# The last five tiles enter the slot table by one-hot products on TensorE

**Profiler page.** How to read it: one execution, slowest core, us unless ns; L and a number is a source line. 1 busy time by engine, 2 the same in 40 slices (tenths; PEclk the granted TensorE clock), 3 DMA queues, 4 the chain that set the end, 5 groups by cost and what they waited for, 6 DMA issues and landing times.

```text
span 1021.6 us, 15087 instructions
## 1 busy us (share of the span) xinstructions
PE 955.1 (93%) x4578; PEld 759.6 (74%) x4578; DVE 672.6 (66%) x1214; ACT 509.8 (50%) x1025; POOL 485.3 (48%) x575
## 2 busy tenths in 40 slices
PE   5999999999999999978789999899999999999785
PEld 4888878888888888766578777677777677778573
DVE  5987777969697877854336665556665566644575
ACT  4533434344353534432336666556566465653776
POOL 3002355555556555674643454445454445431665
PEclk9999999999999999978899999999999899999998
DMA  5343434424343416273237999999999999968973
GB/s 171 104 144 104 127 86 116 138 87 128 124 117 104 129 55 196 69 277 95 65 116 221 289 320 300 316 304 306 321 298 318 282 306 301 316 143 283 394 291 124
DMA packets 113599, 203.94 MB, mean 200 GB/s; under 512 B 19440, under 2 KB 55280, under 8 KB 112496
## 3 DMA queue, kind: packets, MB, share of 16 engines
q1 hardware_dynamic: 92032, 159.87, 48.0%
q0 software_dynamic: 20480, 35.77, 15.6%
q10 hardware_dynamic: 1008, 7.34, 1.9%
HBM read 143.03 MB, written 59.90 MB: 199 GB/s over the span
## 4 chain that ended last, share of the span: by engine, by line
PE 28%; DMA 14%; issue 6%; ACT 4%; POOL 3%; DVE 3%; another core or an unknown queue 1%; POOLq 0%; ACTq 0%; DVEq 0%
PE bank L1479 26%; DMA acc_rows<-eo,table_sb 10%; DMA xg<-x_rows,table_sb 4%; PE bank L1696 2%; ACT wgu_hi L830 1%; POOL fin_rstd L1464 1%; DVE x1t_lo L1061 1%; DVE fin L1079 1%; PE bank L1733 1%; ACT eo L836 1%; POOL fin_mean L1456 1%; POOL acc_rows L1430 0%; POOL fin_rstd L1462 0%; PE bank L1567 0%
## 5 line engine op out<-in xcount | busy, mean ns | idle before, releaser
L1385 POOL DMA_INDIRECT slot_table<-tokens,slot_of x192 | 206.2, 1074 | 131.7 <-DVE slot_of L1044 72.3
L1430 POOL DMA_INDIRECT acc_rows<-eo,table_sb x64 | 111.5, 1742 | 184.4 <-ACT eo L836 145.8
L1479 PE MATMUL bank<-x_hi,wqkv_hi 128*128 128x512 f32 x384 | 154.2, 401 | 10.3 <-DVE wqkv_lo L922 10.3
L1479 PE MATMUL bank<-x_hi,wqkv_lo 128*128 128x512 f32 x384 | 151.1, 393 | 0.0
L1479 PE MATMUL bank<-x_lo,wqkv_hi 128*128 128x512 f32 x384 | 151.0, 393 | 0.0
L1261 DVE TENSOR_TENSOR wgu_lo<-wgu,wgu_hi 128x1536 fp32r<-128x1536 f32 x64 | 112.4, 1758 | 43.8 <-ACT wgu_hi L830 42.4
L1479 PE MATMUL bank<-wdn,hid_et 96*128 96x512 f32 x256 | 122.3, 600 | 0.8 <-ACT hid_et L873 0.8
L830 ACT CAST wgu_hi<-wgu 128x1536 fp32r<-128x1536 f32 x64 | 94.4, 1476 | 0.0
L611 ACT ACTIVATE e<-bank 128x512 f32<-128x512 f32 x64 | 38.0, 594 | 111.2 <-PE bank L1479 95.0
L1479 PEld LDWEIGHTS bank<-x_hi,wqkv_hi 128*128 128x128 f32 x384 | 72.9, 190 | 25.0 <-DVE wqkv_lo L922 10.7
L1479 PE MATMUL bank<-wgu_hi,xgt_hi 128*128 128x384 f32 x256 | 91.4, 357 | 0.0
(11 more groups left out here) (158 smaller groups left out, 2205.5 us busy)
## 6 DMA issues: line engine op xcount, KB each, us to landing
wgu<-w_gu SPq DMA_DIRECT2D x64, 768.0 KB
wdn<-w_down SPq DMA_DIRECT2D x64, 384.0 KB
xres<-x SPq DMA_DIRECT2D x32, 256.0 KB
x_turned<-x1t SPq DMA_DIRECT2D x32, 256.0 KB
x_rows<-x SPq DMA_DIRECT2D x32, 256.0 KB
acc_rows<-x SPq DMA_DIRECT2D x32, 256.0 KB
fin<-acc_rows SPq DMA_DIRECT2D x8, 1024.0 KB, 12.9
odd<-acc_rows SPq DMA_DIRECT2D x8, 1024.0 KB, 13.9
```

The lines of the kernel that those rows point to most:

```text
L1385: pool.indirect_dma_start(table_dram, bass.IndirectOffsetOnAxis(slot_of[:, i, k:k + 1], 0), tokens[:, i:i + 1], None, bounds_check=SLOTS - ...
L1430: pool.indirect_dma_start(acc_dram[e % 2], bass.IndirectOffsetOnAxis(table_sb[:, e:e + 1], 0), eo[eo_slot[e]][:, :], None, bounds_check=T ...
L1479: mm = pe.matmul(out_ap, a, b, start=first and i == 0, stop=final and i == len(products) - 1)
```

**Old kernel.**

| | before |
|---|---|
| median of 3 runs | 1020.66 us |
| profiled execution, its own time | 1023.38 us |
| its span in the profile | 1021.6 us |
| TensorE busy | 955.1 us (93%) |
| VectorE busy | 672.6 us (66%) |
| ScalarE busy | 509.8 us (50%) |
| GpSimd busy | 485.3 us (48%) |
| scatters into the table | 192, 1074 ns each |
| DMA | 203.94 MB, mean 200 GB/s |

**Task.**

```python
x = layernorm(x + attention(x))          # 16 heads, decaying running sums over tokens
scores = softmax(x @ gate_w.T)           # 64 experts
topk_w, topk_idx = top_k(scores, 6)
# table of 64 experts x 128 slots: the first 128 tokens (in order) that chose the expert
buf_tok = full((64, 128), T).at[sorted_e, pos].set(sorted_tok, mode='drop')
gx = xp[buf_tok]                         # gather of rows; slot value T is a row of zeros
g, u = split(gx @ gate_up_proj)          # 512 -> 2 x 192
eo = (silu(g) * u) @ down_proj * buf_w
routed = zeros.at[buf_tok].add(eo)
shared = (silu(x @ sg.T) * (x @ su.T)) @ sd.T      # 384 inner
x = layernorm(x + routed + shared)
```

**Change tried.** Tiles 27 to 31 no longer use scatters. For each of them VectorE builds, for the six choices of each token, a mask of the slot (128 columns) and a mask of the expert (64 columns) that is scaled by the distance of the token from the last one. TensorE multiplies them and adds all into one PSUM bank; the first 27 tiles' table is loaded early from DRAM, and `join_tables` takes the smaller of the two entries in SBUF. Further, the number of units ahead of the experts goes from 18 to 10 (seven among the last tiles and three behind them), the units among the experts stay 22, and the end has 32 instead of 24, with its early tiles placed one to a unit. The last tiles' turning, gate and routing are reordered, one unit instead of two lies between them, one block instead of two has its shared rows written to DRAM (`SET`), and the split of the shared down weights comes earlier. New buffers, semaphores and constants are left out below.

```diff
     IH = I // 2
     SLOTS = E * CAP
     HW = D // HEADS
-    TAIL = 3
+    TAIL = 4
     EARLY = NB - TAIL
-    SET = 2
+    SET = 1
     NG, ND, NXG, AHEAD = 4, 3, 5, 3
     STEPS = NB * KC
     UNITS = 2 * SC + NJ // 2
...
     slot_of = att.place("slot_of", [P, NT, TOP_K], U32)
     tokens = att.place("tokens", [P, NT], U32)
     zeros = att.place("zeros", [P, P])
+
+
+    slot_is = [att.place(f"slot_is{i}", [P, TOP_K, P], BF16) for i in range(2)]
+    slot_no = att.place("slot_no", [P, P])
+    left_here = att.place("left_here", [P, 1])
+    position = att.place("position", [P, TOP_K])
+    table_f = att.place("table_f", [P, E])
+    table_hot = att.place("table_hot", [P, E])
+
+    over_num = Map(nc, num_at + 2 * 4 * BT, num_at + 4 * 4 * BT)
+    expert_is = over_num.place("expert_is", [P, TOP_K, E], BF16)
+    left_low = [over_num.place(f"left_low{i}", [P, TOP_K, E], BF16) for i in range(2)]
+    left_high = [over_num.place(f"left_high{i}", [P, TOP_K, E], BF16) for i in range(2)]
 
     chunk = 3 * KC * P * 4
     half = KC * BT * 4
...
         return c == 0 and at < 2 and 0 <= it - 1 < NB
 
     LAST = NT - NJ
-    AMONG_LAST = 11
+    HOT = LAST - 1
+    AMONG_LAST = 7
     done = AMONG_LAST
-    COVER = 7
-    BEFORE_EXPERTS = (COVER - 3, 2, 1)
+    BEFORE_EXPERTS = (1, 1, 1)
     done += sum(BEFORE_EXPERTS)
     fills_of = []
     first_units, total = done, EARLY * UNITS
...
 
     early = [(b, j) for b in range(EARLY) for j in range(NJ)]
     UNITS_LEFT = TAIL * UNITS
-    EARLY_AFTER = {6: 2, 7: 2, 8: 2, 9: 2, 10: 1, 11: 1, 12: 1, 13: 1, 15: 1, 16: 2, 17: 1, 18: 1, 19: 1, 20: 1, 21: 1}
+    EARLY_AFTER = {**{i: 1 for i in range(8, 14)}, **{i: 1 for i in range(16, 22)}, **{i: 1 for i in range(24, 28)}}
     assert sum(EARLY_AFTER.values()) == len(early)
 
     fin_order, fins_after = [], []
...
 
         send_ps = [banks[6], banks[4]]
         xg_ps, gu_ps, ht_ps, eo_ps = banks[3], banks[4:6], banks[6], banks[7]
+        hot_ps = banks[6]
 
 
         decay_in, gate_in, table_cleared, table_in = sem("decay_in"), sem("gate_in"), sem("table_cleared"), sem("table_in")
...
         stage_in, x_in, xres_in = sems("stage_in", NJ), sems("x_in", 2), sems("xres_in", 2)
         x1_out, acc_out, x1t_out, score_out = sems("x1_out", NJ), sems("acc_out", NJ), sems("x1t_out", 2), sems("score_out", 2)
         scattered = sem("scattered")
+        position_done, expert_is_done, hot_built, hot_mm, table_done = (
+            sem("position_done"), sem("expert_is_done"), sem("hot_built"), sem("hot_mm"), sem("table_done"))
+
+        SCALED, ROUNDED = 1, 2
+        TABLE_READ, TABLE_TURNED, TABLE_JOINED = 1, 2, 3
         gu_in, dn_in, xg_in, rows_added = sems("gu_in", NG), sems("dn_in", ND), sems("xg_in", NXG), sems("rows_added", 2)
         zeroed, shared_out, x1t_in = sem("zeroed"), sems("shared_out", SET), sem("x1t_in")
         fin_in, odd_in, fin_out = sems("fin_in", NFA), sems("odd_in", NFB), sems("fin_out", NFA)
...
                 store_x1(i)
                 store_turned(i)
                 store_score(i)
+                if i == NT - 2:
+                    sp.wait_ge(scattered, 16 * TOP_K * HOT)
+                    sp.dma_start(table_sb[:, :], table_v).then_inc(table_in, 16)
             set_sums(0)
 
             for lane in range(2):
...
             for lane in range(NJ):
                 sp.wait_ge(x1_out[lane], 16 * NT // NJ)
                 sp.wait_ge(acc_out[lane], 16 * NT // NJ)
-            sp.wait_ge(scattered, 16 * TOP_K * NT)
-            sp.dma_start(table_sb[:, :], table_v).then_inc(table_in, 16)
-            set_sums(1)
             for e in range(NE):
                 if e + NG < NE:
                     load_gate_up(e + NG)
...
                     if b == 1 and j == 0:
                         act.wait_ge(rest_mm, NT)
                         act.wait_ge(out_mm, NT)
-                        act.wait_ge(slot_done, NT)
+                        act.wait_ge(table_done, TABLE_JOINED)
                     if b >= len(shared_rows) and j == 0:
                         act.wait_ge(shared_out[b - len(shared_rows)], 16)
                     act.copy(shared_rows[b % len(shared_rows)][:, j, :], proj_ps[rows_take[b, j] % 3][:, :]).then_inc(rows_copied, 1)
...
                         split_x1t(0)
 
             apply_x1(LAST - 3)
+            split_shared(2, "d", sd_hi, sd_stage)
             copy_turned(LAST - 3)
             scale_score(LAST - 4)
             apply_x1(LAST - 2)
...
             apply_x1(LAST - 1)
             unit()
             copy_turned(LAST - 1)
-            split_shared(2, "d", sd_hi, sd_stage)
             copy_logits(LAST - 1)
+            apply_x1(LAST)
+            copy_turned(LAST)
             scale_score(LAST - 1)
+            apply_x1(LAST + 1)
             unit()
             for i in range(LAST, NT):
-                apply_x1(i)
-                copy_turned(i)
+                copy_logits(i)
+                if i + 1 < NT:
+                    copy_turned(i + 1)
+                scale_score(i)
+                if i + 2 < NT:
+                    apply_x1(i + 2)
                 unit()
-                copy_logits(i)
-                unit()
-                scale_score(i)
 
             def split_rows(e):
                 act.wait_ge(xgt_mm, e + 1)
...
                 unit()
             act.wait_ge(rest_mm, NT)
             act.wait_ge(out_mm, NT)
-            act.wait_ge(slot_done, NT)
-            act.wait_ge(scattered, 16 * TOP_K * NT)
+            act.wait_ge(hot_mm, NT - HOT)
+            act.wait_ge(scattered, 16 * TOP_K * HOT)
             for lane in range(2):
                 act.wait_ge(x1t_out[lane], 16 * NT // 2)
             for lane in range(NJ):
                 act.wait_ge(x1_out[lane], 16 * NT // NJ)
                 act.wait_ge(acc_out[lane], 16 * NT // NJ)
-            act.wait_ge(table_in, 16)
             for e in range(2):
                 split_expert(e)
             for _ in range(BEFORE_EXPERTS[1]):
...
                     dve.wait_ge(score_done, i)
                 dve.reciprocal(r_sum[:, :], e_sum[:, :]).then_inc(r_sum_done, 1)
 
+            def place_hot(i):
+
+                n = i - HOT
+                if n:
+                    dve.wait_ge(hot_built, n)
+                    dve.wait_ge(position_done, 2 * (n - 1) + ROUNDED)
+                else:
+                    dve.wait_ge(consts, C_HOT)
+                dve.tensor_scalar(position[:, :], nearest[:, 0:TOP_K], -1.0 / E, (BIG - (E - 1) / 2) / E, ALU.mult,
+                                  ALU.add).then_inc(position_done, 1)
+                dve.wait_ge(nearest_done, i + 1)
+                dve.wait_ge(placed_done, i + 1)
+                dve.tensor_tensor(expert_is[:, :, :], before_end[:, :].unsqueeze(1).to_broadcast([P, TOP_K, E]),
+                                  nearest[:, 0:TOP_K].unsqueeze(2).to_broadcast([P, TOP_K, E]), ALU.is_equal).then_inc(expert_is_done, 1)
+
+                dve.wait_ge(position_done, 2 * n + SCALED)
+                dve.tensor_scalar(position[:, :], position[:, :], float(1 << 23), float(1 << 23), ALU.add,
+                                  ALU.subtract).then_inc(position_done, 1)
+                dve.wait_ge(expert_is_done, n + 1)
+                if n >= 2:
+                    dve.wait_ge(hot_mm, n - 1)
+                dve.tensor_scalar(left_low[n % 2][:, :, :], expert_is[:, :, :], left_here[:, 0:1], None, ALU.mult)
+                if i + 1 < NT:
+                    dve.tensor_scalar(left_high[n % 2][:, :, :], expert_is[:, :, :], float(P * (NT - 1 - i)), None, ALU.mult)
+                dve.wait_ge(position_done, 2 * n + ROUNDED)
+                dve.tensor_tensor(slot_is[n % 2][:, :, :], slot_no[:, :].unsqueeze(1).to_broadcast([P, TOP_K, P]),
+                                  position[:, :].unsqueeze(2).to_broadcast([P, TOP_K, P]), ALU.is_equal).then_inc(hot_built, 1)
+
+            def join_tables():
+
+                dve.wait_ge(table_in, 16)
+                dve.tensor_copy(table_f[:, :], table_sb[:, :]).then_inc(table_done, 1)
+                dve.wait_ge(hot_mm, NT - HOT)
+                dve.tensor_scalar(table_hot[:, :], hot_ps[:, 0:E], -1.0, float(T), ALU.mult, ALU.add).then_inc(table_done, 1)
+                dve.wait_ge(table_done, TABLE_TURNED)
+                dve.tensor_tensor(table_sb[:, :], table_hot[:, :], table_f[:, :], ALU.min).then_inc(table_done, 1)
+
             def place(i):
                 dve.wait_ge(before_mm, i + 1)
                 dve.wait_ge(any_done, i + 1)
                 if i:
                     dve.wait_ge(nearest_done, i)
+                if i > HOT:
+                    dve.wait_ge(expert_is_done, i - HOT)
                 dve.tensor_tensor(before_end[:, :], any_choice[i % 2][:, :], count_ps[:, 0:E], ALU.mult).then_inc(placed_done, 1)
                 dve.wait_ge(placed_done, i + 1)
                 if i:
-                    dve.wait_ge(slot_done, i)
+                    dve.wait_ge(slot_done, min(i, HOT))
```

(60 more changed lines are left out.)

**Predicted.** The experts were taken to wait for the complete slot table. From 1020.7 us, a first gather 29 us earlier was subtracted and 13 us of longer end added, giving 1005 us, range 995 to 1017.

**After the run.** The kernel now needs 3.1% less time.

The changed kernel takes 992.73 us (median of 10 runs, 986.26 to 996.42) where the kernel before takes 1023.75 us (median of 10): a ratio of 0.9693, 95% interval 0.9658 to 0.9728, or 31 us less. The forecast was 1005 us with a range from 995 to 1017.

What follows compares the result with a forecast made beforehand.

Steps and rivals of the forecast that it cites:

- this path: Ahead of the experts: they wait for the complete slot table; thirty scatters (0.97 us plus 0.30 between two) and its round trip go.
- the chain of the last four tiles "from about 480": Ahead of the experts: four tiles from about 480 end near 508, first gather near 509, 29 us earlier.
- Three microseconds for the masks, seven for a tile: Serial chain of the last four tiles: 3 us for six VectorE operations on one-hot masks, 7 us for a tile.
- The way to no gain: Tile chain needs 9 to 10 us a tile, gather only 20 us earlier, end grows by 25 us: 1026 us.
- Twenty-five microseconds of units off the path: TensorE ahead of the experts: the eight units that move cost 6 x 2.81 + 2 x 4.2 = 25 us.
- The end grows by 13 us: End of the kernel, 32 units instead of 24: 25 us of units less 12 us of recovered stalls.
- the recovered stalls: TensorE at the end: 93 us for units worth 74; wider tile spacing recovers about 12 of 19 us of stalls.
- The expert loop keeps its length: Expert loop: keeps its 22 units and its transfers, and so its length.

**Why the direction was right and the size too small.**

The kernel became 3.1% faster, 992.7 us against 1005 forecast, and 2 us below the range.

**The main cause.** The experts start earlier because the table no longer waits for GpSimd. With the five last tiles scattered again and all else as changed, the kernel takes 1013.1 us (ratio 0.9931 to the kernel before, against 0.9693): about 24 us of the gain hang on that. The first gather moves from 538.1 to 499.0 us; with the scatters back it is at 523.8. The forecast named this path and it held: eighteen of the scatters in a row took 1.28 us each, and with the entries of these tiles simply left out the gather came no earlier, counted from the end of the attention, than with one-hot products (74.0 and 72.4 us, against 98.4 with scatters). Some 6 to 7 of the 24 us are not the scatters' own time: a gap of 4.3 us among them and 2.5 us more ahead of the table's load stand behind results of TensorE that came late. They were gone where these scatters were left out.

The Trainium skill, page "DMA: Bandwidth & Descriptors", section "Anatomy of one DMA", puts most of a fixed 2 us of a DMA that GpSimd issues on the confirmation that the last byte has landed. The trace of the kernel before agrees: the table's load, which waits for the last scatter, was issued 2.2 us after that scatter began (533.31 to 535.50). With the scatters back it was 4.7 us, as the load then stood behind a store that was itself late.

**The step that failed: the chain of the last four tiles "from about 480".** That is near the kernel before, where the gate product of tile 28 ran at 484.3 us; in the changed kernel it ran at 471.1. From there to the gather it took 27.9 us, where the forecast had 29 (480 to 509). So nearly the whole miss of 10 us at the gather is the start. Most of it comes from the split of the shared down weights, which stands earlier in the changed kernel and to which the forecast gave no price. With the split alone put back the gate product ran at 480.7 us, of which 2.9 us are a longer attention, and the kernel took 1000.0 us instead of 992.7 (by the ratios to the kernel before, 10 us more). With that shift alone the kernel before took 1010.0 us, 1.0% less. With the late split VectorE stands idle for 6.6 to 7.3 us ahead of the placing of tile 26, and with the early one it does not.

**Three microseconds for the masks, seven for a tile.** Too high: the masks take 2.0 us (466.62 to 468.65 for tile 27), and the tiles were placed 5.6 us apart. The way to no gain of which the forecast warned, 9 to 10 us a tile, did not come. That the length from the start to the gather came out right is luck: the four tiles took 23.4 us (471.1 to 494.5) instead of 28, and the rounding of the next block (2.5 us) and the join put 4.5 us behind them where the forecast had 1.

**Twenty-five microseconds of units off the path.** The path lost less. With the eight units put back ahead of the experts, the first transposes came 19.5 us later and the end shrank by 9.0 us; the kernel took 998.1 us, 0.7% more. The units are worth about 7 us by the timed runs and 12.5 us in the profiled pair. With scatters they bring nothing that can be measured: both with the early split and with scatters, 10 units ahead of the experts (and the new order of the last tiles) took 1013.1 us and 18 units (and the old order) 1010.0, as GpSimd sets the pace there. So the moved units pay only beside the one-hot entry, while that entry keeps most of its worth without them, and the single worths (24 us for the entry, 7 for the units, 10 for the split) overlap and may not be added up.

**The end grows by 13 us.** It grew by 9.1 us; the mechanism was right, the recovered stalls were 16 us rather than 12. By the forecast's own unit costs the 24 units before were worth 76 us and not 74, which leaves 17 us of stalls, so nearly all went. With the 16 early output tiles packed behind ten units again instead of spaced over twenty, the end took 126.7 us instead of 113.9 and the kernel 1001.4 us; TensorE was busy for 9.6 of 20 us while the DMA engines were full.

**The expert loop keeps its length.** It became 5.1 us shorter in the profiled pair. TensorE's waits for gathered rows in it fell from 9.8 to 4.2 us. That is not shown to come from the change: the kernel before with only the split moved has a loop of 366.2 us, as short as the changed kernel's 366.5, and the other variants lie between 366 and 370. Gather, loop and end together are 19 us off the forecast in the profiled pair (10, 5 and 4); the timed medians differ by 31 us and not by the pair's 35.

**What to carry to other kernels.**

When small indirect transfers by one engine are the last link before a stage, count that engine's serial time from where its work becomes ready; shortening the other engines' work does nothing until that chain is gone. Work moved to the end of a kernel is cheap where it widens the spacing of a burst of transfers, so price it together with the stalls that it fills. And do not take a start time from the old trace for a new chain if the change also reorders what stands ahead of it: a gap there with no releaser shown is a term of the sum.

**What the runs showed of the hardware that was not expected.**

A small result of TensorE sometimes reaches the engine that waits for it 2 to 10 us late, and the profile names no releaser for the wait. Usually VectorE starts 0.04 us behind a count product that it waits for. Its late starts were 6.6 and 2.3 us in the kernel before, 7.3 us in the changed kernel with the late split, and 4.1 and 6.5 us in the kernel with the scatters back; in the last, ScalarE waited at the same times too, and once more for 10.5 us until 517.3.

It is not VectorE that is slow. The semaphore times in the trace show TensorE's signal late, and VectorE starts 0.02 us behind it. In the kernel before, three results whose matmul records end at 451.98, 452.02 and 455.70 are all signalled between 460.38 and 460.54. A matmul's end is modelled in the profile, so it stays open whether the products or only their signals were late.

In all of these GpSimd was issuing scatters when the wait began. Of the seven late signals, five came 1.4 to 2.0 us behind the end of a run of scatters (460.4 behind 458.6 and 502.1 behind 500.7 in the kernel before, 462.3 behind 460.4 with the late split, 497.9 behind 495.9 and 517.3 behind 515.4 with the scatters back), and two inside a run (481.0 and 490.9). Instruction loads do not line up with them: three stand at 451 to 453 us in the kernel before and in the one with the early split alike, and none between 472 and 500 with the scatters back.

No such wait of VectorE stood in the second stage of the five other kernels, though GpSimd scattered in each of them too, at least up to tile 26. Moving one rounding operation of 1.75 us on VectorE, with its counterpart on ScalarE, made the first one go and come, and leaving the late scatters out removed those at 481.7 and 498.8. So the waits depend on the arrangement, and they cost real time (1.0% in the timed runs); what holds the results back is not settled by these runs.
